# A mixture-of-experts and linear-attention block on one core: plain gathers summed by VectorE, the residual of the first norm through an identity product, a new order into the experts' loop, and routing shares by ScalarE and VectorE

**Profile.** The page is one execution under the profiler, slowest core; times in us unless marked ns, Lnnn a source line. Parts: engine busy times, 40 slices in busy tenths (PEclk is TensorE's granted clock), DMA queues, the critical chain, the costliest instruction groups (busy, mean ns, idle before and its releaser), DMA issues.

```text
span 306.6 us, 6457 instructions
## 1 busy us (share of the span) xinstructions
PE 282.0 (92%) x1708; PEld 242.5 (79%) x1709; DVE 149.4 (49%) x371; ACT 122.8 (40%) x289; POOL 218.0 (71%) x187
## 2 busy tenths in 40 slices
PE   7698896999699899999999999999999999998943
PEld 6354785889579788989889898888989888888832
DVE  2774799989533333343433334333333433324853
ACT  3675254566533334334343433434343343432021
POOL 4479977777779999749799479159349337788860
PEclk9999999999779999999999999999999999999985
DMA  6999992346732633613615615614711425446862
GB/s 203 374 352 366 390 385 73 113 136 215 223 121 68 201 110 80 231 57 89 235 52 190 189 53 190 206 54 135 246 52 53 139 73 169 138 93 107 193 162 83
DMA packets 33535, 50.59 MB, mean 165 GB/s; under 512 B 3057, under 2 KB 28913, under 8 KB 32498
## 3 DMA queue, kind: packets, MB, share of 16 engines
q1 hardware_dynamic: 26704, 30.17, 30.2%
q0 software_dynamic: 6528, 20.19, 22.7%
q10 hardware_dynamic: 290, 0.08, 0.2%
HBM read 28.21 MB, written 22.21 MB: 164 GB/s over the span
## 4 chain that ended last, share of the span: by engine, by line
PE 51%; POOL 28%; issue 8%; DMA 5%; DVE 4%; ACT 1%; POOLq 1%; SPq 1%; DVEq 0%; ACTq 0%
PE bank L885 27%; PE bank L905 13%; POOL rows L438 10%; PE bank L894 4%; POOL gu_h L536 4%; DMA xs<-in_x 3%; POOL gu_h L528 2%; POOL gu_l L528 2%; POOL gu_l L536 2%; PE bank L855 2%; PE bank L982 2%; POOL gu_l L476 2%; PE bank L820 1%; DMA dn_h<-given,slots_i 1%; POOL gu_h L464 1%
## 5 line engine op out<-in xcount | busy, mean ns | idle before, releaser
L885 PE MATMUL bank<-gu_h,parts_j 128*128 x312 | 103.0, 411 | 2.6 <-issue 1.8
L885 PEld LDWEIGHTS bank<-gu_h,parts_j 128*128 128x128 f32 x312 | 56.8, 192 | 13.9 <-issue 3.0
L885 PE MATMUL bank<-gu_l,parts_j 128*128 x156 | 62.4, 400 | 0.0
L1214 DVE TENSOR_TENSOR parts_j<-bank,parts_j 128x512 fp32r<-128x512 f32 x39 | 27.0, 692 | 66.6 <-ACT parts_j L681 66.6
L905 PE MATMUL bank<-dn_h,parts_j 128*128 x312 | 56.5, 279 | 1.6 <-DVE parts_j L1214 1.6
L1208 DVE SCALAR_TENSOR_TENSOR work_j<-bank,wrow,work_j 128x512 f32<-128x512 f32 x39 | 29.3, 751 | 53.8 <-PE bank L885 53.8
L905 PEld LDWEIGHTS bank<-dn_h,parts_j 128*128 128x128 f32 x312 | 50.2, 188 | 5.4 <-issue 1.8
L686 ACT ACTIVATE work_j<-bank 128x256 f32<-128x256 f32 x39 | 15.0, 384 | 86.5 <-PE bank L905 86.5
L464 POOL TENSOR_TENSOR gu_h<-st_gu,ones 128x2048 fp32r<-128x2048 f32 x7 | 25.2, 3600 | 32.4 <-PE bank L905 32.4
L905 PE MATMUL bank<-dn_l,parts_j 128*128 x156 | 43.7, 280 | 0.0
L438 POOL DMA_INDIRECT rows<-xn,slots_i x32 | 31.6, 987 | 10.4 <-issue 8.5
(11 more groups left out here) (159 smaller groups left out, 448.0 us busy)
## 6 DMA issues: line engine op xcount, KB each, us to landing
st_gu<-in_w_gu POOLq DMA_DIRECT2D x6, 1024.0 KB, 5.2
rows<-parts_j SPq DMA_DIRECT2D x1, 5304.0 KB, 23.7
xg<-rows SPq DMA_DIRECT2D x39, 136.0 KB, 2.1
given<-parts_j SPq DMA_DIRECT2D x1, 4992.0 KB, 22.0
given<-work_j SPq DMA_DIRECT2D x39, 128.0 KB
work_j<-in_w_dn POOLq DMA_DIRECT2D x6, 512.0 KB, 4.2
st_gu<-in_w_gu SPq DMA_DIRECT2D x2, 1024.0 KB, 15.4
work_a<-in_x POOLq DMA_DIRECT2D x4, 512.0 KB, 4.8
```

The source lines that it names most:

```text
L885: ins = pe.matmul(bank[2 * up + u][:, :], a[:, u, k, :], c, start=(n == 0), stop=(n == 3 * KD - 1))
L1214: dve.tensor_tensor(dT_l[:, u, :, :], bank[4][:, :], dT_h[:, u, :, :].bitcast(F32), ALU.subtract).then_inc(s_dT, 1)
```

**Starting point.**

| | before |
|---|---|
| median of 3 runs | 308.28 us (308.23 to 309.29) |
| profiled execution | 308.4 us, span 306.6 us |
| TensorE busy / weight loads | 282.0 us (92%) / 242.5 us |
| GpSimd busy | 218.0 us (71%) |
| VectorE busy | 149.4 us (49%) |
| ScalarE busy | 122.8 us (40%) |
| granted TensorE clock 0 to 82, 82 to 106, 106 to 292 us | 0.99 to 1.00, 0.88, 1.00 |
| granted TensorE clock 292 to 299, 299 to 307 us | 0.79, 0.50 |
| last product of the last job ends | about 278.5 us |
| first gather of results issued | 249.13 us |
| identity products of the last rows in the chain | 297.24 us, 4.65 us |
| TensorE idle ahead of the first matmul of expert 1 (at 105.57 us) | 0.80 us |

**Computes.**

```python
xn = layernorm(x)
# attention branch
h = layernorm(xn) * ln_w + ln_b
Q, K, V = split(h @ W_in + b_in)          # 3 x 256 columns
Q, K = rope(Q), rope(K)                   # first half of the columns
A = sum_over_sequence(K / norm(K) * V)    # one row of 256 for each of 8 sequences
s = (A * Q) @ W_out + b_out + xn
# expert branch: 8 experts, top 2, I = 512
w = softmax over the two largest of xn @ gate_weight.T
f = sum over the chosen experts e of w_e * (silu(xn @ G_e.T) * (xn @ U_e.T)) @ D_e.T
out = x + s * silu(f)
```

**Change tried.**

- All 32 gathers of results are plain. The higher copy goes into the space of x, and VectorE sums the two copies for each pair of tiles, two pairs ahead of the pair that it finishes. The output is made in place in the second copy of x.
- GpSimd adds the output bias to the first norm. For the last six pairs TensorE adds this through an identity product into the bank of the output projection; for the first two, VectorE adds it. Each of the 8 output projections has a bank of its own.
- Ahead of the experts' loop the first turn of sorted rows stands between the two projections of the last sequence, the second turn behind the first gate product, and the load of the first experts' numbers comes earlier. The readiness of an expert's weights is told in two parts, gate and up, and then down.
- The two powers on GpSimd that gave the routing shares are an exponential on ScalarE (with a table load before and after it) and a reciprocal on VectorE. The slots are computed ahead of the second rotation of that sequence.

Declarations of tensors and semaphores are left out.

```diff
@@ -36,7 +36,7 @@
 XA_PIECES = 4
-OUT_BANKS = (7, 5)
+OUT_BANKS = (7, 5, 0, 1, 2, 3, 4, 6)
 FIRST_GU = 4
 FIRST_PARTS = 6
...
@@ -45,7 +45,9 @@
 FIRST_LOW = {1: (0,), 2: (1,), 3: (2,), 4: (3,), 5: (4,), 6: (5,)}
-ADD_AFTER = {1: range(0, 4), 2: range(4, 8), 3: range(8, 12), 4: range(12, 16)}
+REST_AFTER = {2: (0, 1), 3: (2, 3), 4: (4, 5), 5: (6, 7)}
+REST_DVE = (0, 1)
...
@@ -140,8 +140,6 @@
         second = sb("second", [P, ET])
         both = sb("both", [P, ET])
         cum = sb("cum", [P, ET])
-        base_e = sb("base_e", [P, 1])
-        minus1 = sb("minus1", [P, 1])
         slot = sb("slot", [P, ET])
         ranks = sb("ranks", [P, ET + E])
         rt = sb("rt", [P, 8, NT])
...
@@ -184,19 +182,17 @@
-        def tiles_of(tensor, *dims):
-            names = "abcd"[:len(dims)]
-            flat = tensor.rearrange(f"p {' '.join(names)} -> p ({' '.join(names)})").bitcast(F32)
-            return [flat[:, n:n + D] for n in range(0, math.prod(dims), D)]
         free = (E - 2) % RW
-        y_lo = tiles_of(gu_h[:, free, :, :], KD, 2 * I) + tiles_of(gu_l[:, free, :, :], KD, 2 * I)
-        y_hi = tiles_of(dn_h[:, free, :, :], KI, D)
-        y_pairs = [g[:, free, k, :].bitcast(F32)[:, n:n + 2 * D] for g in (gu_h, gu_l) for k in range(KD)
-                   for n in range(0, 2 * I, 2 * D)]
+        y_lo = [g[:, free, k, :].bitcast(F32)[:, n:n + D] for g in (gu_h, gu_l) for k in range(KD)
+                for n in range(0, 2 * I, D)]
+        y_lo_pairs = [g[:, free, k, :].bitcast(F32)[:, n:n + 2 * D].rearrange("p (t d) -> p t d", t=2)
+                      for g in (gu_h, gu_l) for k in range(KD) for n in range(0, 2 * I, 2 * D)]
+        y_hi = [xs[:, t, :] for t in range(NT)]
         GATES = 4
-        gate = st_gu[:, :, :].rearrange("p k c -> p (k c)").rearrange("p (n c) -> p n c", n=GATES)
+        LEAD = 2
+        gate = st_gu[:, :, :].rearrange("p k c -> p (k c)").rearrange("p (n t d) -> p n t d", n=GATES, t=2)
         work_a = sb("work_a", [P, 4608])
         cut = cutter(work_a, 4608)
...
@@ -338,23 +334,25 @@
             sp.wait_ge(s_first_lo, FIRST_GU)
+            sp.sem_inc(s_ready, 1)
             sp.dma_start(st_gu[:, :, :], w_gu[:, 1, :, :]).then_inc(s_stgu1, 16)
             sp.sem_inc(s_all, 1)
             sp.wait_ge(s_jobs, 1)
+            rows_needed = [sp.value_load(needed[0:1, j:j + 1], min_val=1, max_val=2) for j in range(AHEAD_LOADS)]
             for n in range(NT // SWAPS):
                 sp.wait_ge(s_scat_lo[n], 16 * SWAPS)
             def early_load(j):
-                sp.wait_ge(s_all, sp.value_load(needed[0:1, j:j + 1], min_val=1, max_val=2))
+                sp.wait_ge(s_all, rows_needed[j])
                 load(j, j % 2)
             for j in range(2):
                 early_load(j)
             sp.wait_ge(s_first_lo, FIRST_PARTS)
-            sp.sem_inc(s_ready, 1)
+            sp.sem_inc(s_ready_dn, 1)
             sp.dma_start(st_dn, w_dn[:, 1, :, :]).then_inc(s_stdn1, 16)
             for j in range(2, AHEAD_LOADS):
                 early_load(j)
...
@@ -371,7 +369,7 @@
             outs = out.rearrange("(t p) d -> p t d", p=P)
             for k in range(NT // 2):
                 sp.wait_ge(s_o, k + 1)
-                sp.dma_start(outs[:, 2 * k:2 * k + 2, :], ss[:, 2 * k:2 * k + 2, :]).then_inc(s_ost, 16)
+                sp.dma_start(outs[:, 2 * k:2 * k + 2, :], x_again[:, 2 * k:2 * k + 2, :]).then_inc(s_ost, 16)
             sp.wait_ge(s_ost, 16 * (NT // 2))
...
@@ -414,11 +410,9 @@
             def weights():
-                m2, larger, ahead, more, ex = (rt[:, n, :] for n in (2, 4, 5, 6, 7))
+                larger, ahead, more, ex = (rt[:, n, :] for n in (4, 5, 6, 7))
                 pool.wait_ge(s_ahead, 1)
-                link(pool.tensor_tensor(ex, base_e[:, 0:1].broadcast_to([P, NT]), m2, ALU.pow))
-                link(pool.tensor_scalar(larger, ex, 1.0, None, ALU.add))
-                link(pool.tensor_tensor(larger, larger, minus1[:, 0:1].broadcast_to([P, NT]), ALU.pow))
+                pool.wait_ge(s_share, 1)
                 link(pool.tensor_tensor(ex, ex, larger, ALU.mult))
                 link(pool.tensor_tensor(more, larger, ex, ALU.subtract))
...
@@ -477,12 +471,13 @@
                 if e + 1 < E:
                     pool.dma_start(staged, src[:, e + 1, :, :]).then_inc(s_st, 16)
-            def add_input(tiles):
+            def rest(k):
+                two = slice(2 * k, 2 * k + 2)
                 pool.wait_ge(s_bout, 16)
-                pool.wait_ge(s_xn_act, NT - POOL_TILES)
-                for t in tiles:
-                    pool.tensor_tensor(ss[:, t, :], xn[:, t, 0:D], bout[:, :], ALU.add).then_inc(s_biased, 1)
+                pool.tensor_tensor(xn[:, two, 0:D], xn[:, two, 0:D],
+                                   bout[:, :].rearrange("p (a d) -> p a d", a=1).broadcast_to([P, 2, D]),
+                                   ALU.add).then_inc(s_rest, 1)
             def out_weights():
                 pool.wait_ge(s_wout, 16)
...
@@ -505,10 +500,11 @@
                 if e >= RW:
                     pool.wait_ge(s_down, ended(e - RW) + CREDIT)
                 split_part(e, st_gu[:, :, :], s_stgu1, s_stgu, gu_h, gu_l, w_gu)
+                pool.sem_inc(s_ready, 1)
                 split_part(e, st_dn, s_stdn1, s_stdn, dn_h, dn_l, w_dn)
-                pool.sem_inc(s_ready, 1)
-                if e in ADD_AFTER:
-                    add_input(ADD_AFTER[e])
+                pool.sem_inc(s_ready_dn, 1)
+                for k in REST_AFTER.get(e, ()):
+                    rest(k)
                 if e == 1:
                     out_weights()
                 if e >= E - XA_PIECES:
...
@@ -531,16 +527,9 @@
             stored(E - 1)
             pool.wait_ge(s_stored, 2)
             for t in range(NT):
-                if t < ADDED:
-                    pool.wait_ge(s_lo[t], 16)
-                    pool.indirect_dma_start(
-                        y_lo[t], None, given,
-                        bass.IndirectOffsetOnAxis(slots_i[:, 1, t:t + 1], axis=0),
-                        compute_op=ALU.add).then_inc(s_hi[t], 16)
-                else:
-                    pool.indirect_dma_start(
-                        y_hi[t - ADDED], None, given,
-                        bass.IndirectOffsetOnAxis(slots_i[:, 1, t:t + 1], axis=0)).then_inc(s_hi[t], 16)
+                pool.indirect_dma_start(
+                    y_hi[t], None, given,
+                    bass.IndirectOffsetOnAxis(slots_i[:, 1, t:t + 1], axis=0)).then_inc(s_hi[t], 16)
         @block.scalar
...
@@ -651,11 +640,16 @@
             for u in range(TPB):
                 copy_right(0, 0, u)
             norms(0, 0)
+            act.activation(unused[:, 1:2], ones[:, 0:1], ACT.Exp)
+            act.wait_ge(s_second, 1)
+            act.activation(rt[:, 7, :], rt[:, 2, :], ACT.Exp).then_inc(s_ex, 1)
+            act.activation(unused[:, 2:3], ones[:, 0:1], ACT.Sqrt)
             for b in range(B - 1):
                 copy_right(b + 1, (b + 1) % 2, 0)
-                copy_right(b + 1, (b + 1) % 2, 1)
                 if b == B - 2:
                     turned(0, 0, bank[7])
+                copy_right(b + 1, (b + 1) % 2, 1)
                 mix(b)
                 norms(b + 1, (b + 1) % 2)
                 if b < 2:
...
@@ -703,18 +697,10 @@
                 result(j, j % 2, j // 2)
             def gates(k):
-                if 2 * k < ADDED:
-                    for t in (2 * k, 2 * k + 1):
-                        act.wait_ge(s_hi[t], 16)
-                    y = y_pairs[k]
-                else:
-                    act.wait_ge(s_f, k - ADDED // 2 + 1)
-                    y = bank[k % GATES][:, :]
-                past(act, s_o, k - GATES + 1)
-                act.activation(gate[:, k % GATES, :], y, ACT.Silu).then_inc(s_g, 1)
-            act.wait_ge(s_ready, E)
+                act.wait_ge(s_sum, k + 1)
+                here = gate[:, k % GATES, :, :]
+                act.activation(here, here, ACT.Silu).then_inc(s_g, 1)
             for k in range(NT // 2):
                 gates(k)
...
@@ -838,14 +824,16 @@
                 ins.then_inc(s_qTp, 1)
             def project_out(b):
-                past(pe, s_sum, b - 1)
                 for u in range(TPB):
-                    o = bank[OUT_BANKS[b % 2]][:, u * D:(u + 1) * D]
+                    o = bank[OUT_BANKS[b]][:, u * D:(u + 1) * D]
                     for k in range(KD):
                         for n, (a, c) in enumerate(((hT_h, wout_h), (hT_l, wout_h), (hT_h, wout_l))):
                             ins = pe.matmul(o, a[:, b, u, k, :], c[:, k, :], start=(k == 0 and n == 0),
-                                            stop=(k == KD - 1 and n == 2))
-                ins.then_inc(s_att, 1)
+                                            stop=(b in REST_DVE and k == KD - 1 and n == 2))
+                    if b not in REST_DVE:
+                        ins = pe.matmul(o, ident, xn[:, TPB * b + u, 0:D], start=False, stop=True)
```

(103 more changed lines are left out.)

**After the run.** Change in run time: -2.9%.

The changed kernel takes 299.76 us (297.94 to 301.37, 4 runs) against 308.37 us before (308.23 to 309.29, 4 runs): ratio 0.9713, 95% interval 0.9652 to 0.9774. Measured once more on another chip it took 298.37 us (297.35 to 298.94) against 308.62 us (306.06 to 310.55), ratio 0.9671 (0.9616 to 0.9726). It is faster by 8.6 us in the first measurement; 14 us were forecast, and the time lies 0.3 us above the range. The profiled execution was the fastest of the first four: 297.94 us, span 296.1 us, mean clock 0.997. The four clocks and times belong together: 0.997, 0.994, 0.989, 0.983 with 297.94, 299.30, 300.22, 301.37 us.

The account below looks back on a forecast made before the run. TensorE was taken to bound the experts' loop and GpSimd's gather issues the end, with VectorE limiting the end after the change. Savings of 9 + 2.8 + 0.8 + 1.5 = 14 us gave 294.3 us, range 291 to 299.5 us.

Parts of the forecast that it names:

- the two main parts: The kernel's end, 9 us saved, and the entry before the experts' loop, 2.8, 0.8 and 1.5 us saved.
- the tail behind the experts' loop: End of the kernel: 9 us gained, limited by VectorE finishing about 16 us behind the loop's end, not by the gathers.
- the plain gathers at the end: End of the kernel, GpSimd's string of 32 gather issues: 12 accumulating ones made plain save 7 us.
- the order into the experts' loop: Before the loop: the second turn and register loads leave TensorE's idle spot, saving about 2.8 us.
- the weights announced in two parts: Wait at 105.57 us: announcing the weights in two parts saves 0.8 us.
- half of a possible 3 us of clock: First matmuls of the loop at half clock: another 3 us if the clock holds, half counted, 1.5 us.
- the term of the identity products: End of the kernel: TensorE's projections together with the identity product need about 14 us.
- VectorE's two extra passes: End of the kernel: VectorE has two extra passes for the first norm, within its about 16 us.
- The pace of 0.65 us: End of the kernel: VectorE has three passes of about 0.65 us for each of eight pairs.
- the slots come some 2 us earlier: Ahead of the loop: scatters begin at about 45.7 instead of 48.92 us, only keeping expert 1's split ahead of TensorE.
- The way to a slower time: ScalarE's table loads and VectorE's wait delay attention; identity products make TensorE finish last at half clock: about 311 us; slower 0.02.

**Why the prediction was wrong, and what it had right.**

The direction and the two main parts were right; the size was not, 8.6 us instead of 14. Three terms were wrong: the tail behind the experts' loop returned less than was counted, the loop's step grew, and slots computed earlier cost time where they were priced at nothing.

**Main cause of the gain: the plain gathers at the end.** The prediction said that GpSimd's unbroken string of gather issues bounds the end and that a plain issue takes 0.96 us with a gap of 0.30 where an accumulating one takes 1.54 with the same gap. The trace of the changed kernel has 0.96 for most of the 16 later gathers, 1.02 to 1.28 for four of them, and the gap of 0.30. From the first of the 32 issues to the last it is 39.8 us (245.87 to 285.66) instead of 47.6 (249.13 to 296.73), so the plain form saved 7.8 us of issues where 7 were counted. With accumulating gathers put back for 12 tiles the kernel took 305.01 us, so the plain form carries 5.2 us of the 8.6; from the first product with W_out to the end of the span that kernel needs 26.2 us, the changed one 20.6.

**Second cause: the order into the experts' loop.** The forecast took 2.8 us of idle time, 0.8 us for the weights announced in two parts and half of a possible 3 us of clock, 5.1 in all; at the sixth job the changed kernel is 4.6 us ahead. It got there differently. Less idle time went than was counted: 1.14 and 1.75 us became 0.72 and 0.46, and the first gate product starts only 1.3 us earlier. But the clock held in full: the first two gate matmuls take 0.72 us, not 1.22. With the old order put back the kernel took 303.73 us, 4.0 us more, with idle times of 1.15 and 2.16 us and a granted clock of 0.50 (1.2 of 2.4 GHz) between 84 and 88 us. The Trainium skill, page "TensorE: Matmul & The Clock Gate", Part 1: The HAM clock gate, says the array's default is the slow clock and that activity releases it. The trace agrees in its direction: 0.50 behind these two idle times, 1.00 in the same stretch of the changed kernel.

**First step that failed: the end was under-sized for the engines that took over from GpSimd.** The forecast said that VectorE finishes about 16 us behind the loop's end, that TensorE's projections need about 14, and that the tail therefore returns 9 us. From the first product with W_out VectorE needs 18.1 us (275.51 to 293.56) and TensorE 16.6 (to 292.12). For TensorE the term of the identity products was mis-sized: they take 0.43 us for each tile, 5.2 us for 12. The projections themselves take 0.70 us for each of 16 tiles, 11.2 in all, so the forecast of 14 left 2.8 us for them, about half. That alone set nothing: with these 12 products left out the tail still lasted 20.8 us, against 20.6. In that run VectorE's 24 passes from its first projected pair take 0.70 us each, waits included (0.6 us of them for the last gather), and it cannot start them for 1.6 us. So the tail returned 7.6 us instead of 9 (28.2 us before and 20.6 after, to the end of the span). Putting VectorE's two extra passes in the sum was right. The pace of 0.65 us was not, as 24 passes in 16.4 us are 0.68 each (277.13 to 293.56), nor was a start without a wait: the first of these passes starts 1.6 us behind the first product with W_out.

**Second step that failed: the loop was taken to stay as it is.** Its step grew from 4.855 to 4.90 us, which costs 1.5 us over 33 steps, a term that the forecast lacked. The wait for the second announcement that the change put into the down product is not the reason: with it removed the step was still 4.90 us. The reason is where the operands lie. The change dropped two 4-byte constants that it no longer used, and so every tensor behind them, the jobs' turned rows and hidden values among them, moved down by 64 bytes on each partition; the experts' weights lie ahead of them and stayed. With the two constants declared again, and no instruction changed, in the kernel that computes its slots late as before the change (see the third step), the step was 4.855 us and that kernel took 295.74 us instead of 297.62. Which of the moved tensors matters, and through what, was not tried.

**Third step that failed: "the slots come some 2 us earlier" was priced as free.** The slots are each token's place in the sorted list, which the scatters need. The scatters did begin at 46.02 us, close to the forecast 45.7. But VectorE computes the slots ahead of the rotation and the products that TensorE waits for, and TensorE now stands still for 3.36 us at 47 us. The idle time itself costs little, as with the slots computed late again the span is only 0.4 us shorter. It costs clock, and not the same in each execution. With early slots the granted clock between 47 and 51 us is 0.50 to 0.69 in four of five profiled executions, of kernels that differ only elsewhere, and 1.00 in the fifth; with late slots it is 1.00 in all three. Where it fell to 0.65, the first gate product came 34.9 us behind the idle time, and 33.7 us in the profile at full clock, so this fall cost 1.2 us. With late slots all times lay between 297.54 and 298.2 us; with early slots eight runs lay between 297.35 and 301.37 us, with a median of 298.7 us. The profile taken first is the one at full clock, so this loss could not be read from it. The Trainium skill, page "TensorE: Matmul & The Clock Gate", Part 1: The HAM clock gate, says that how many matmuls run slow varies between runs of one kernel. The eight runs agree, with mean clocks of 0.983 to 0.997. The fall is the likeliest source of the 1.8 us between the profiled execution and the median of the first four, which is not shown, as only one of these was profiled. Some executions also have slow stretches earlier, for instance 0.83 between 10 and 20 us without the identity products, and 0.91 between 0 and 10 us in the fastest kernel here, which has late slots. So not all of the scatter belongs to the slots, and the mean clock alone does not tell where it fell.

**The sum.** Of the 14 us forecast 5.4 are missing. By the two profiles the entry accounts for 0.5 of them, the loop's step for 1.5, the way from the last job to the first product with W_out for 0.2 and the tail for 1.4. The other 1.8 us lie between the profiled execution and the median, most likely clock. The two parts put back one at a time cost 5.2 and 4.0 us, together more than the 8.6 gained, since the longer step and the early slots took part of the gain away.

**The way to a slower time** did not come about: the forecast named ScalarE's two table loads, and TensorE finishing last at half clock. The loads take 1.28 us each, at 37.43 and 39.05 us, in a gap where ScalarE waited 3.39 us for VectorE before the change, and the second ends ahead of the next rotated tile at 41.22. The Trainium skill, page "ScalarE: Activation LUTs", What ACT_TABLE_LOAD costs, has 1283 ns for the load; the trace agrees. TensorE's last product did release the last VectorE passes, but at a granted clock of 1.00.

What announcing the weights in two parts is worth was understated at 0.8 us. With one announcement (and late slots) TensorE, now ahead, stood still for 4.55 us and restarted at half clock (two gate matmuls in 1.21 us), and the kernel took 305.25 us instead of 297.62.

**What to carry to other kernels.**

When the engine that ends a kernel is relieved, price each of the others from the same starting point, waits for the first input included; here VectorE and the gathers stood right behind TensorE, so leaving out 5.2 us of TensorE's work at the end returned nothing. Ahead of moving an engine's side work forward, ask which other engine then waits in one piece: one idle time of 3.4 us cost more here than two of 0.9 and 1.6, since the clock fell behind it in four of five profiled executions. And compare the length of a loop's step before and after, even where its code is untouched.

**What was not expected of the hardware.**

A shift of operands by 64 bytes changed TensorE's time for the same instructions by 1%: 12 down matmuls took 1.44 us instead of 1.41, and 12 gate and up matmuls 2.80 and 2.82 in turn instead of 2.79, all at a granted clock of 1.00. Two kernels with the same instructions, 295.74 and 297.62 us, differ in nothing else. The loop's steps give 1.5 of these 1.9 us.
